# Four transformer blocks in one kernel: attention values normalised between VectorE's 32x32 transposes from the second layer on

### Which function is being tuned?

```python
q, k, v = heads(h @ w_q + b_q), heads(src @ w_k + b_k), heads(src @ w_v + b_v)
attn = softmax(einsum('bqhd,bkhd->bhqk', q, k) * scale, axis=-1)
o = einsum('bhqk,bkhd->bqhd', attn, v).reshape(B, L, 256)
x = x + gate * (o @ w_o + b_o)
```

### What does the change do?

For layers 1 to 3 the steps `o`, `out_turn`, `out_back` and `ot` are gone. A new VectorE step `sq` transposes the 32x32 squares of the bank of `V` into SBUF; `on` takes the reciprocals and multiplies from there, and transposes the squares back into `oT`, which now has two buffers. The values' bias is added when the values are evicted (`ve`), in layers 1 and 2. Heads are laid out in the bank in another order, in layer 0 too. In layer 0 the first four rows of modulation get buffers of their own in `hid`. All orders of steps and transfers are new, with seven boundaries between spans in place of five.

```diff
+def squared(l):
+    return l > 0
...
+    if kind in ("o", "out_turn", "out_back", "ot"):
+        return not squared(l)
+    if kind == "sq":
+        return squared(l)
...
-        oT = sb("oT", [P, KC, T])
+        oT = sb("oT", [P, 2, KC, T])
+        bv = sb("bv", [P, 2, C])
...
+        squares = lnT[:, 0, :]
+        normed = lnT[:, 1, 0:C]
...
+        def rows_free(engine, g, a, i):
+
+            n = UNIT_NO[g, a, i]
+            if n >= 2:
+                wait(engine, "out_proj", *UNITS[n - 2])
+
+        def rows_of(n):
+
+            if n < EARLY - 1:
+                return hid[0:B, 2 * n:2 * n + 2, :].rearrange("p f n -> p (f n)")
+            return mrow[:, n % 2, :]
...
                 elif kind == "ve":
...
+                        if biased:
+                            ins = nc.vector.tensor_tensor(vaug[:, a, q, :, 0:D], values,
+                                                          bv[:, a, :].rearrange("p (h d) -> p h d", h=H), ALU.add)
+                        else:
+                            ins = nc.vector.tensor_copy(vaug[:, a, q, :, 0:D], values)
...
+                elif kind == "sq":
+                    wait(dve, "V", g, a, i)
+                    if NTH["sq", g, a, i] > 1:
+                        dve.wait_ge(s["on"], NTH["on", g, a, i] - 1)
+                    nc.vector.transpose(squares, work_bank(("V", g, a, i))[:, :]).then_inc(s["sq"], 1)
+                elif kind == "on" and squared(l):
+                    wait(dve, "sq", g, a, i)
+                    rows_free(dve, g, a, i)
+                    by_head = squares.rearrange("p (h x) -> p h x", x=DP)
+                    link(nc.vector.reciprocal(rsum[:, :], by_head[:, :, D]))
+
+                    link(nc.vector.tensor_tensor(
+                        normed.rearrange("p (n e d) -> p e n d", e=2, d=D),
+                        squares.rearrange("p (e n x) -> p e n x", e=2, x=DP)[:, :, :, 0:D],
+                        rsum[:, :].rearrange("p (e n) -> p e n", e=2).unsqueeze(3).to_broadcast([P, 2, H // 2, D]), ALU.mult))
+                    nc.vector.transpose(oT[:, UNIT_NO[g, a, i] % 2, :, :].rearrange("p c t -> p (c t)"), normed).then_inc(s["on"], 1)
...
-                    for h in range(H):
-                        n, q = divmod(h, HG)
-                        r, m = h % 8 // 2, h % 2 + 2 * (h // 8)
-                        ins = mm(dst[q * DP:(q + 1) * DP, n * T:(n + 1) * T], vaug[:, a, i, h, :], probT[:, r, m, :],
-                                 start=True, stop=True)
-                        if n == HG - 1:
-                            ins.then_inc(s["V"], 1)
+                    for n in range(HG):
+                        for q in range(R):
+                            e, c = divmod(n, KC)
+                            ins = mm(dst[q * DP:(q + 1) * DP, n * T:(n + 1) * T], vaug[:, a, i, 8 * c + 2 * q + e, :],
+                                     probT[:, q, e + 2 * c, :], start=True, stop=True)
+                            if n == HG - 1:
+                                ins.then_inc(s["V"], 1)
...
-                    wait(pe, "ot", g, a, i)
+                    wait(pe, "on" if squared(l) else "ot", g, a, i)
```

More of the change, by code:

```diff
@@ L51 @@
 S, X, M, CX = 0, 1, 2, 3
-SPANS = (1, PAIRS, 2 * PAIRS, 3 * PAIRS, N - 2)
+SPANS = (1, PAIRS - 1, PAIRS, 2 * PAIRS, 3 * PAIRS - 1, 3 * PAIRS, N - 2)
 ORDER = {
     "pe": (
[L61 to L91, removed]
@@ new lines @@
+        """q.X0+0 S.X0+0 mtn.M4+1 mch.M0+4 mtn.M6+0 t.S0+1 x_turn.S0+2 t.S1+1 mch.M3+2 ctx_turn.X0+1 mtn.M5+1
+        t.S2+1 t.S3+1 mtn.M2+2 mch.M1+6 v.X0+0 mtn.M0+10 k.S0+2 t.X0+0 S.S1+1 mch.M4+2 t.X1+0 V.S0+1 mch.M2+4
+        t.X2+0 mtn.M1+6 t.X3+0 q.S0+2 t.S4+1 out_turn.S0+1 mtn.M3+2 S.X1+0 V.X0+0 t.S5+1 mch.M6+1 t.S6+1
+        out_turn.X0+0 t.S7+1 out_back.S0+1 V.S1+1 out_proj.S0+1 out_turn.S1+1 out_back.X0+0 out_back.S1+1
+        out_proj.S1+1 t.X4+0 mch.M5+2 S.S0+2 v.S0+2 x_turn.X0+1 out_proj.X0+0 k.X0+1 t.X5+0""",
@@ new lines @@
+        """t.X6-1 q.X0+0 t.X7-1 grp.M0+1 x_turn.S0+2 mtn.M6+0 S.X0+0 V.X1-1 t.S0+1 grp.M1+1 t.S1+1 out_turn.X1-1
+        mch.M5+1 t.S2+1 grp.M2+1 out_back.X1-1 mtn.M5+1 t.S3+1 ctx_turn.X0+1 out_proj.X1-1 V.S0+1 grp.M3+1
+        out_turn.S0+1 mch.M6+1 t.X0+0 down.M1-2 x_turn.M0-1 v.X0+0 t.X1+0 up.M0-1 up.M1-1 S.S1+1 up.M2-1 up.M3-1
+        t.X2+0 up.M4-1 t.X3+0 up.M5-1 out_back.S0+1 S.X1+0 V.X0+0 t.S4+1 t.S5+1 out_proj.S0+1 t.S7+1 t.S6+1
+        k.X0+1 out_turn.X0+0 V.S1+1 v.S0+2 out_turn.S1+1 out_back.X0+0 up.M6-1 out_back.S1+1 up.M7-1
@@ new lines @@
+        out_proj.S1+1 k.S0+2 q.S0+2 t.X4+0 down.M0-1 out_proj.X0+0 x_turn.X0+1 S.S0+2 grp.M4+1 t.X5+0""",
+        """t.X6-1 q.X0+0 t.S1+1 t.X7-1 S.X0+0 V.X1-1 t.S0+1 out_turn.X1-1 t.S2+1 t.S3+1 out_back.X1-1 V.S0+1
+        out_proj.X1-1 down.M1-2 t.X0+0 x_turn.S0+2 t.X1+0 v.X0+0 S.S1+1 t.X2+0 t.X3+0 x_turn.M0-1 t.S4+1 t.S5+1
+        V.X0+0 S.X1+0 out_turn.X0+0 up.M0-1 up.M1-1 out_proj.S0+1 t.S6+1 t.S7+1 up.M2-1 q.S0+2 up.M3-1 up.M4-1""",
+        """up.M5-2 up.M6-2 k.S0+1 up.M7-2 V.S1+0 t.X4-1 out_back.X0+2 down.M0-2 t.X5-1 out_proj.S1+0 out_proj.X0-1
@@ new lines @@
+        S.S0+1 ctx_turn.X0+0 t.X6-1 t.X7-1 v.S0+1 V.X1-1 t.S0+1 x_turn.X0+0 out_turn.X1-1 k.X0+0 out_back.X1-1
+        q.X0+0 t.S1+1 t.S2+1 out_proj.X1-1 S.X0+0 t.S3+1 v.X0+0 x_turn.S0+2 down.M1-2 x_turn.M0-1 V.S0+1 S.S1+1
+        t.X0+0 t.X1+0 up.M0-1 up.M1-1 t.X2+0 q.S0+2 t.X3+0 up.M2-1 out_proj.S0+1 up.M3-1 t.S4+1 V.X0+0 S.X1+0
+        t.S5+1 up.M4-1 t.S7+1 t.S6+1""",
+        """k.S0+1 V.S1+0 t.X4-1 down.M0-2 t.X5-1 out_proj.S1+0 out_proj.X0-1 S.S0+1 t.X6-1 t.X7-1 v.S0+1 V.X1-1
+        t.S0+1 x_turn.X0+0 k.X0+0 q.X0+0 t.S1+1 t.S2+1 out_proj.X1-1 S.X0+0 t.S3+1 v.X0+0 x_turn.S0+2 down.M1-2
@@ new lines @@
+        x_turn.M0-1 V.S0+1 S.S1+1 t.X0+0 t.X1+0 up.M0-1 up.M1-1 t.X2+0 q.S0+2 t.X3+0 up.M2-1 out_proj.S0+1
+        up.M3-1 t.S4+1 V.X0+0 S.X1+0 t.S5+1 t.S7+1 t.S6+1""",
+        """k.S0+1 t.X4-1 V.S1+0 t.X5-1 k.X0+0 t.X6-1 down.M0-2 out_proj.S1+0 t.X7-1 out_proj.X0-1 S.S0+1 V.X1-1
+        down.M1-2 out_proj.X1-1 x_turn.X0+0 v.S0+1 t.S0+1 x_turn.S0+2 t.S1+1 v.X0+0 t.S2+1 q.X0+0 t.S3+1 q.S0+2
+        x_turn.M0-1 S.X0+0 V.S0+1 up.M0-1 up.M1-1 up.M2-1 S.S1+1""",
+        """t.X0-1 t.X1-1 up.M3-2 k.S0+1 t.X2-1 out_proj.S0+0 t.X3-1 t.S4+0 t.S5+0 t.S6+0 V.X0-1 S.X1-1 t.S7+0
@@ new lines @@
+        k.X0+0 t.X4-1 V.S1+0 down.M0-2 t.X5-1 S.S0+1 t.X6-1 t.X7-1 out_proj.X0-1 out_proj.S1+0 V.X1-1 down.M1-2
+        out_proj.X1-1 x_turn.X0+0 v.S0+1 x_turn.S0+2 q.X0+0 t.S0+1 t.S1+1 v.X0+0 t.S2+1 t.S3+1 q.S0+2
+        x_turn.M0-1 S.X0+0 V.S0+1 up.M0-1 up.M1-1 up.M2-1 S.S1+1""",
+        """up.M3-5 t.X6-3 t.X5-3 out_proj.S1-2 S.S0-1 down.M0-5 t.X7-3 out_proj.X0-3 v.S0-1 x_turn.X0-2 V.X1-3
+        x_turn.M0-4 q.X0-2 t.S1-1 t.S0-1 down.M1-5 t.S2-1 t.S3-1 v.X0-2 S.X0-2 up.M0-4 t.X0-2 out_proj.X1-3
@@ L92 @@
+        V.S0-1 S.S1-1 t.X1-2 up.M1-4 t.X2-2 t.X3-2 k.S0+6 k.X0-1 t.S4-1 V.X0-2 t.S5-1 S.X1-2 t.S6-1 up.M2-4
+        t.S7-1 out_proj.S0-1 V.S1-1 t.X4-2""",
     ),
     "act": (
-        """norm.X0+0 h.X0+0 e.S0+1 qe.X0+0 e.S1+1 me.M2+3 ch.X0+1 xe.X0+0 me.M5+0 xe.X1+0 e.S2+1 xe.X2+0 e.S3+1
-        me.M6+0 h.S0+2 xe.X3+0 e.X0+0 o.S0+1 e.X1+0 e.X2+0 ke.S0+2 qe.S0+2 norm.S0+3 e.X3+0 me.M0+8 e.S4+1
-        e.S5+1 e.S6+1 me.M1+8 o.X0+0 e.S7+1 xe.X4+0 me.M3+2 ot.S0+1 xe.X5+0 o.S1+1 e.X4+0 ke.X0+1 me.M4+2
@@ L97 @@
[L97 to L108, removed]
@@ L114 @@
-        ua.M3-2 qe.X0+0 km.X0+0 norm.M0-1 o.S0+1 e.X0+0 h.M0-1 e.X1+0 e.X2+0 e.X3+0 e.S4+1 e.S5+1 o.X0+0 ot.S0+1
-        e.S6+1 e.S7+1 ua.M0-1 o.S1+1 ua.M1-1 ot.X0+0 e.X4+0""",
+        """me.M1+2 me.M4+1 qe.X0+0 xe.X0+0 e.S0+1 h.S0+2 e.S1+1 me.M6+0 ch.X0+1 xe.X1+0 me.M2+2 e.S2+1 xe.X2+0
+        me.M5+1 e.S3+1 xe.X3+0 ke.S0+2 e.X0+0 e.X1+0 e.X2+0 o.S0+1 qe.S0+2 e.X3+0 me.M0+9 e.S4+1 xe.X4+0
+        norm.S0+3 e.S5+1 o.X0+0 e.S6+1 e.S7+1 ot.S0+1 o.S1+1 xe.X5+0 ot.S1+1 e.X4+0 xe.X6+0 ot.X0+0 xe.X7+0
@@ new lines @@
+        me.M3+2 norm.X0+1 h.X0+1 ke.X0+1""",
+        """e.X5-1 go.M4+0 e.X6-1 qe.X0+0 go.M0+1 e.X7-1 norm.S0+3 me.M6+0 h.S0+2 o.X1-1 e.S0+1 go.M1+1 xe.X0+0
+        e.S1+1 e.S2+1 go.M2+1 ot.X1-1 e.S3+1 me.M5+1 xe.X1+0 ch.X0+1 o.S0+1 go.M3+1 norm.M0-1 e.X0+0 h.M0-1
+        e.X1+0 xe.X2+0 xe.X3+0 ua.M0-1 ua.M1-1 ua.M2-1 ua.M3-1 e.X2+0 e.X3+0 ua.M4-1 ua.M5-1 ot.S0+1 e.S4+1
+        o.X0+0 e.S5+1 e.S6+1 e.S7+1 xe.X4+0 ke.X0+1 o.S1+1 xe.X5+0 ot.X0+0 ua.M6-1 ot.S1+1 ua.M7-1 xe.X6+0
+        ke.S0+2 qe.S0+2 e.X4+0 norm.X0+1 xe.X7+0 h.X0+1""",
@@ new lines @@
+        """e.X5-1 e.X6-1 qe.X0+0 e.X7-1 e.S0+1 e.S1+1 o.X1-1 e.S2+1 e.S3+1 ot.X1-1 xe.X0+0 xe.X1+0 xe.X2+0 xe.X3+0
+        e.X0+0 h.S0+2 norm.M0-1 e.X1+0 norm.S0+3 e.X2+0 e.X3+0 h.M0-1 o.X0+0 e.S4+1 e.S5+1 ua.M0-1 ua.M1-1
+        e.S6+1 xe.X4+0 xe.X5+0 e.S7+1 ua.M2-1 ua.M3-1 qe.S0+2 ua.M4-1 xe.X6+0 ua.M5-1 ua.M6-1 ke.S0+2 ua.M7-1
+        e.X4+0 xe.X7+0 norm.C0+1 ot.X0+0""",
+        """e.X5-1 e.X6-1 ch.X0+0 e.X7-1 norm.X0+0 o.X1-1 e.S0+1 h.X0+0 ke.X0+0 ot.X1-1 qe.X0+0 e.S1+1 e.S2+1 h.S0+2
```

(73 more changed lines are left out.)

109 lines of the change are left out of this document (50 added, 59 removed), and 4 rows, old and new, of the table ORDER.

### Where does the old version spend its time?

One profiled execution on the slowest core, in us unless ns is written; L12 is line 12 of the kernel. 1 busy time (PEld: TensorE's weight loads), 2 busy tenths in 40 slices (PEclk: granted clock), 3 DMA queues, 4 the chain that ended last, 5 costly groups with the idle time before them and its releaser, 6 DMA issues.

```text
span 1749.0 us, 39705 instructions
## 1 busy us (share of the span) xinstructions
PE 1674.0 (96%) x13963; PEld 1380.5 (79%) x13963; DVE 1297.9 (74%) x3810; ACT 1222.1 (70%) x2648; POOL 531.8 (30%) x724
## 2 busy tenths in 40 slices
...
DMA packets 54777, 67.41 MB, mean 39 GB/s; under 512 B 3644, under 2 KB 45880, under 8 KB 54312
## 3 DMA queue, kind: packets, MB, share of 16 engines
...
...
## 4 chain that ended last, share of the span: by engine, by line
PE 79%; DVE 12%; issue 4%; ACT 3%; SPq 1%; DMA 0%; POOL 0%; ACTq 0%; DVEq 0%; POOLq 0%
PE bank L1316 14%; PE bank L1276 11%; PE bank L1245 11%; PE bank L1327 10%; PE bank L1265 7%; PE bank L1242 6%; PE bank L1286 6%; PE bank L1306 5%; PE bank L1175 2%; DVE arena L1008 2%; PE bank L1293 2%; DVE arena L1021 2%; DVE top L1004 2%; DVE top L1018 2%; PE bank L1298 1%
## 5 line engine op out<-in xcount | busy, mean ns | idle before, releaser
L1095 DVE TENSOR_REDUCE mx<-bank 128x4 f32<-128x512 f32 x448 | 305.3, 682 | 110.0 <-PE bank L1265 110.0
L930 ACT ACTIVATE arena<-bank 128x512 f32<-128x512 f32 x448 | 253.6, 601 | 109.7 <-PE bank L1276 98.2
L1099 DVE TENSOR_TENSOR arena<-bank,mx 128x512 f32<-128x512 f32 x448 | 309.9, 692 | 16.5 <-PE bank L1276 1.2
L1316 PE MATMUL bank<-arena,wm 128*128 128x256 f32 x1280 | 302.1, 381 | 0.2 <-ACT arena L827 0.2
L1276 PE MATMUL bank<-const,arena 128*128 128x128 f32 x2048 | 290.5, 277 | 6.0 <-DVE xr L1033 1.8
L1276 PEld LDWEIGHTS bank<-const,arena 128*128 128x128 f32 x2048 | 235.2, 142 | 58.3 <-issue 35.3
L1316 PEld LDWEIGHTS bank<-arena,wm 128*128 128x128 f32 x1280 | 233.6, 190 | 32.9 <-issue 5.7
L1245 PE MATMUL bank<-arena,wa 128*128 128x256 f32 x1024 | 246.3, 384 | 1.5 <-ACT arena L827 1.3
L708 POOL TENSOR_TENSOR vare<-mv,const 128x2 f32<-128x2 f32 x104 | 20.3, 195 | 727.2 <-DVE mv L1060 727.2
L1327 PE MATMUL bank<-wm,arena 128*128 128x256 f32 x1024 | 232.1, 380 | 5.9 <-ACT arena L896 4.7
L1327 PEld LDWEIGHTS bank<-wm,arena 128*128 128x128 f32 x1024 | 191.0, 190 | 31.9 <-ACT arena L896 5.9
...
## 6 DMA issues: line engine op xcount, KB each, us to landing
...
```

Of the source, the lines that this page charges most:

```text
L930: nc.scalar.activation(p, src[:, :], ACT.Exp, scale=SCALE).then_inc(s["e"], 1)
L1095: link(nc.vector.tensor_reduce(mx[:, r, :], sc, AX.X, ALU.max))
L1099: nc.vector.tensor_tensor(prob[:, r, :, :], sc, mx[:, r, :].unsqueeze(2).to_broadcast([P, HG, T]), ALU.subtract).then_inc(s["c"], 1)
L1316: ins = mm(dst[:, q * 2 * T:(q + 1) * 2 * T], w1[:, c, col:col + P], hT[:, M, c, :, :].rearrange("p s t -> p (s t)"), start=c == 0, stop=c ...
```

### What were the times without the change?

| | before |
|---|---|
| median of 3 runs | 1752.35 us |
| profiled execution | 1751.21 us |
| span of its trace | 1749.0 us |
| TensorE matmul busy | 1674.0 us (96%) |
| TensorE weight load busy | 1380.5 us (79%) |
| VectorE busy | 1297.9 us (74%) |
| ScalarE busy | 1222.1 us (70%) |
| GpSimd busy | 531.8 us (30%) |
| chain that ended last, TensorE's share | 79% |
| chain that ended last, VectorE's share | 12% |

### What did the forecast say?

The prediction took TensorE to bound the kernel from the second layer on. Of 62 us saved, 42 come through and 14 of the rope layer's 20: 1752 - 42 - 14 = 1696 us, range 1674 to 1718.

### Faster or slower?

Faster: a run takes 3.2% less time than it did.

The changed kernel took 1695.6 us, the median of 4 runs (1691.44 to 1696.22), against 1751.98 us before: a ratio of 0.9678, 95% interval 0.9657 to 0.9699, 56 us less. The profiled execution took 1691.44 us, its span is 1689.2 us; it was the fastest of the four.

The account below looks back on a forecast made before the run.

Parts of the forecast that it names:

- the step that priced a turn by the distance between starts: TensorE, layers 1 to 3: six turns cost 0.65 us a unit, since matmuls overlap; 62 us for 96 units.
- VectorE has room in layers 1 and 2: Two new transposing passes on VectorE, estimated at 1.2 us a unit, are held easily in layers 1 and 2.
- What leaves TensorE should leave the time: From the second layer on, time removed from TensorE shortens the kernel, as long as VectorE can hold what it gets.
- The loss in the rope layer: Last stretch: VectorE at 321 us against 340 for TensorE, 94% busy, loses about 6 us of the 20.
- The start: First layer keeps its work; new order and second buffer of oT worth a few microseconds either way, counted as nothing.
- The forecast's other side: In-order VectorE: if waits for scores do not shrink, 115 us of passes cost about 50 us net; slower, chance 0.05.

### Why was the prediction right in sum, and where its steps missed?

The prediction was 1696 us (1674 to 1718), from 62 us saved on TensorE less some 6 lost in the rope layer; measured 1695.6.

**The main cause.** The gain is TensorE's time for the 576 turns that layers 1 to 3 no longer make. With six turns a unit put back into the changed kernel, and nothing else, it took 1749.89 us against 1750.6 for the kernel before (ratio 0.9998): all 56 us were gone again. TensorE was busy 64.6 us more in that run, 0.112 us a turn. So the step that priced a turn by the distance between starts (0.65 us for six) and not by its length in the profile (0.277 us each, 1.66 us for six) held; by lengths the sum would have been 160 us.

**VectorE has room in layers 1 and 2: right.** It took 95.6 us more in all, and TensorE stayed full, 378.83 of 380 us. Cutting the new passes to 0.55 us a unit in place of 1.15 left the pairs there at 45.6 and 45.2 us. The room is not large: one more pass of 0.71 us a unit made a pair 0.2 and 0.6 us longer.

**"What leaves TensorE should leave the time": too simple.** In the kernel before, with its list and its path kept, four of the six turns left out took TensorE's busy time down by 37.4 us and the time by 19 us only, where that step gives 41. TensorE then waited 0.53 us in every pair, not 0.20, for a norm that the shorter work no longer covered, and 0.23 us for exponentials. The prediction gave the new lists no price of their own. With the turns put back the new lists and the new path together bring nothing (ratio 0.9998), yet lists or path had to change for the turns' time to come out in full; which of the two was not tried.

**The loss in the rope layer: size near, cause half right.** The step said that VectorE, 94% busy, would cost 6 of 20 us there. The pair went from 48.2 to 46.5 us where the turns gave 2.6: 0.9 lost, some 7 us if all eight pairs were like it. VectorE was 90% busy (126.73 of 140 us). But with its passes narrowed the pair stayed at 46.5 us; with ScalarE's table changes for Gelu gone it stayed at 46.6; with both it fell to 45.7. In the changed kernel the pair's wait was one of 0.51 us for ScalarE's exponentials; without the table changes one of 0.75 us for VectorE came in its place. Two waits stood one behind the other, and the step named only VectorE's.

**Not foreseen, in both directions.** In layers 1 and 2 a pair became 3.1 us shorter, not 2.6: 0.5 us over 16 pairs is 8 us more. The kernel before shows where they lay: in its pair from 1073.09 to 1121.37 us the eight groups of turns took 3.09 us from their starts to the next work, since not every group is as cheap as those that the price was taken from. Four turns ahead of a wait took 0.86 us, the wait included, not 0.43:

```profile
1112.48 0.66 PE L1293 MATMUL bank<-const,arena 128*128 128x128 f32 x4
1113.34 0.63 PE L1175 MATMUL bank<-const,arena 128*128 128x128 f32 x4 [0.20 <-ACT arena L847]
```

In the last pairs TensorE idles 21.4 us from 1500 us to the end, against 10.1 before: 11 us back. The waits of the changed kernel from 1540 to 1660 us show for what, VectorE's subtraction of the maximum (L1170) first:

```profile
PE bank L1370 <- DVE arena L1170: 5.0, 3, 2.1
PE bank L1359 <- DVE arena L1170: 2.5, 3, 1.4
PE bank L1370 <- ACT arena L943: 2.0, 2, 1.6
PE bank L1370 <- DVE xr L1097: 1.7, 1, 1.7
```

The waits cost more than their own length. After two of them the granted clock of TensorE was 0.58 of full from 1572 to 1576 us, between its levels of 1.2 and 2.4 GHz, and two groups of matmuls took 1.75 and 2.09 us. With VectorE's new passes cut to about half their time the waits there were shorter, the clock stayed at 1.00, and the same groups took 1.10 and 1.15 us. The changed kernel first, then the one with the shorter passes; in the lines by stretch the clock is the third number from the end:

```profile
1570.20 1.07 PE L1370 MATMUL bank<-const,arena 128*128 128x128 f32 x8 [2.06 <-DVE arena L1170]
1572.32 1.75 PE L1401 MATMUL bank<-wa,oT 128*128 128x256 f32 x4 [1.05 <-DVE oT L1189]
1573.99 2.09 PE L1359 MATMUL bank<-arena 32*128 32x256 f32 x16
...
1572.00:1576.00 4.00, 3.68 (x20) 2.17 (x20) 3.27 (x10) 0.39 (x1) 0.24 (x2) 0.58 0.00 0
```

```profile
1568.90 1.06 PE L1370 MATMUL bank<-const,arena 128*128 128x128 f32 x8 [1.30 <-DVE arena L1170]
1570.13 1.10 PE L1401 MATMUL bank<-wa,oT 128*128 128x256 f32 x4 [0.17 <-DVE oT L1189]
1571.43 1.15 PE L1359 MATMUL bank<-arena 32*128 32x256 f32 x16 [0.20 <-DVE arena L1170]
...
1570.00:1574.00 4.00, 3.67 (x29) 2.84 (x30) 3.86 (x10) 1.09 (x2) 1.86 (x4) 1.00 0.00 0
```

With the shorter passes the end became 4.3 us shorter, about 2 of them idle time and about 2 TensorE's slower work. But 19.3 us of idle time were left there, and 19.3 us too with the turns put back. So the load of the new passes is shown to cost a part of the end; the order of the last pairs may cost the rest, but that was not run.

Added up roughly, 62 us for the turns, 8 more in layers 1 and 2, less 7 in the rope layer, 11 of waiting and 2 of lower clock at the end, give 50 us, and 56 were measured. The rest is not accounted for. The start, which the prediction counted as nothing, is one place for it: in the first 100 us TensorE is busy 75.06 us at a granted clock of 0.95, before 68.70 us at 0.91; no run separates it. That the sum came out within a microsecond is luck; its main term and the direction of its loss are not.

**The forecast's other side**, near 1800 us if VectorE's waits did not shrink, did not come: VectorE's waits for scores (the reductions' idle time) fell from 110.0 to 39.0 us and gave room for the passes. Before, then after:

```profile
L1095 DVE TENSOR_REDUCE mx<-bank 128x4 f32<-128x512 f32 x448 | 305.3, 682 | 110.0 <-PE bank L1265 110.0
```

```profile
L1166 DVE TENSOR_REDUCE mx<-bank 128x4 f32<-128x512 f32 x448 | 302.1, 674 | 39.0 <-PE bank L1359 39.0
```
